# Reading cap counts between the steps of a layer norm, shared by VectorE and ScalarE

## The edit

Reads of bank pair 0 stay on VectorE; reads of pair 1 go to ScalarE, as a sigmoid with slope -64 around the cap. Each pair has its own semaphores. Counts 0 to 8 are read at the steps in `KEEP_AT`, among the steps of the norm, and TensorE's counts stand between its features. Odd features and their scores are copied by VectorE, even ones by ScalarE, and the degrees by both.

```diff
+    STEEP = 64.0
...
+        KEEP_AT = (20, 22, 24, 26, 28, 30, 31, 32, 33)
...
 # tensor
                 if t >= 2:
-                    pe.wait_ge(feat_out, 2 * (t - 1))
+                    pe.wait_ge(feat_out[t % 2], 2 * (t // 2))
...
                     if t >= 1:
-                        pe.wait_ge(kept, 2 * (t - 1) + pair + 1)
+                        pe.wait_ge(kept[pair], t)
...
-                    mm.then_inc(cum_mm, 1)
+                    mm.then_inc(cum_mm[pair], 1)
...
                 if q >= 2:
                     feature_tensor(2 * q - 4)
                     feature_tensor(2 * q - 3)
-            count_tensor(0)
+                    count_tensor(q - 2)
             for t in range(T - 4, T):
                 feature_tensor(t)
+                count_tensor(t - 6)
...
-            for t in range(1, T + 1):
+            for t in range(T - 6, T + 1):
                 count_tensor(t)
...
 # scalar
+            def keep_scalar(t):
+
+                act.wait_ge(cum_mm[1], t + 1)
+                a_.activation(KT[:, t, HALF:N].rearrange("p (b n) -> p b n", b=2), PS[:, 2:4, :], ACT.Sigmoid,
+                              scale=-STEEP, bias=cap_c[:, :], saturate=False).then_inc(kept[1], 1)
+
+            for i in range(FEAT_AT + T):
                 norm_scalar(0, HN0, HT0, i)
...
-                if i >= FEAT_AT:
+                if i >= FEAT_AT and i % 2 == 0:
                     feature_out(i - FEAT_AT)
-            for t in range(LN_STEPS - FEAT_AT, T):
-                feature_out(t)
+                if i in KEEP_AT:
+                    keep_scalar(KEEP_AT.index(i))
+            keep_scalar(9)
             act.wait_ge(srow_mm, 1)
             a_.activation(SROW, PS[:, 6, 0:P], ACT.Copy).then_inc(srow_out, 1)
+            keep_scalar(10)
...
             weights_high(0)
+            for t in range(11, T):
+                keep_scalar(t)
+            act.wait_ge(degb_mm, 2)
+            a_.activation(degb[:, HALF:N].rearrange("p (b n) -> p b n", b=2), PS[:, 2:4, :], ACT.Copy)\
+                .then_inc(degb_cp, 1)
             weights_high(1)
...
-                    if h == 0 and k == 5:
-                        for pair in range(2):
-                            act.wait_ge(degb_mm, pair + 1)
-                            a_.activation(degb[:, pair * HALF:(pair + 1) * HALF].rearrange("p (b n) -> p b n", b=2),
-                                          PS[:, 2 * pair:2 * pair + 2, :], ACT.Copy).then_inc(degb_cp, 1)
 # vector
+            def keep_vector(t):
+
+                sync(cum_mm[0], t + 1)
+                v.tensor_scalar(KT[:, t, 0:HALF].rearrange("p (b n) -> p b n", b=2), PS[:, 0:2, :], CAP + OWN - 0.5,
+                                None, ALU.is_le, saturate=False).then_inc(kept[0], 1)
+
+            def feature_odd(t):
+                sync(feat, t + 1)
...
+                v.tensor_scalar(HF[:, :, t, 0:DH], PS[:, 7, 0:D].rearrange("p (h c) -> p h c", h=H), 1.0 / PR, None,
+                                ALU.mult).then_inc(feat_out[1], 1)
+                v.tensor_scalar(sv[:, :, t], PS[:, 7, D:DC], 1.0 / PR, None, ALU.mult).then_inc(feat_out[1], 1)
...
+                if i >= FEAT_AT and i % 2:
+                    feature_odd(i - FEAT_AT)
+                if i in KEEP_AT:
+                    keep_vector(KEEP_AT.index(i))
...
```

More of the change, by code:

```diff
@@ L156, in gnn_stack_kernel @@
         up_c = sb("up_c", [P, 1], F32)
+        cap_c = sb("cap_c", [P, 1], F32)
         a_sel = sb("a_sel", [P, K, 2 * H], F32)
@@ L196, in wait_layer @@
             eng.wait_ge(ls[k], L * per_layer[k] + n)
-        feat, feat_out, srow_mm, srow_out, srow_st = (sem("feat"), sem("feat_out"), sem("srow_mm"),
-                                                      sem("srow_out"), sem("srow_st"))
+        feat, srow_mm, srow_out, srow_st = sem("feat"), sem("srow_mm"), sem("srow_out"), sem("srow_st")
+        feat_out = [sem("feat_out0"), sem("feat_out1")]
         cmax_l, cmax, tabs_d, tabs_e, tabs = (sem("cmax_l"), sem("cmax"), sem("tabs_d"), sem("tabs_e"), sem("tabs"))
         g_first, g_done, ft_hi, ft_lo = sem("g_first"), sem("g_done"), sem("ft_hi"), sem("ft_lo")
-        cum_mm, kept = sem("cum_mm"), sem("kept")
+        cum_mm, kept = [sem("cum_mm0"), sem("cum_mm1")], [sem("kept0"), sem("kept1")]
         degb_mm, degb_cp, deg_mm, deg_cp, deg_rd = (sem("degb_mm"), sem("degb_cp"), sem("deg_mm"),
@@ L362, in _ @@
             g.memset(up_c[:, :], UP).then_inc(pool_c, 1)
+            g.memset(cap_c[:, :], STEEP * (CAP + OWN - 0.5)).then_inc(pool_c, 1)
             g.memset(brow[:, :], 0.0).then_inc(brow_zero, 1)
-            pool.wait_ge(pool_c, 7)
+            pool.wait_ge(pool_c, 8)
             g.affine_select(out=ident[:, :], in_=ones[:, :], compare_op=ALU.is_equal, fill=0.0, base=0,
@@ L374, in _ @@
                             pattern=[[-1, P]], channel_multiplier=1).then_inc(pool_c, 1)
-            pool.wait_ge(pool_c, 9)
+            pool.wait_ge(pool_c, 10)
             g.affine_select(out=upto[:, :], in_=upto[:, :], compare_op=ALU.is_ge, fill=0.0, base=0,
@@ L389, in _ @@
             pool.wait_ge(tabs_e, 2)
-            pool.wait_ge(feat_out, 2 * T)
+            pool.wait_ge(feat_out[0], T)
+            pool.wait_ge(feat_out[1], T)
             for h in range(1, H):
@@ L597, in _ @@
                     feature_tensor(2 * q - 3)
-            count_tensor(0)
+                    count_tensor(q - 2)
             for t in range(T - 4, T):
                 feature_tensor(t)
-            pe.wait_ge(feat_out, 2 * T)
+                count_tensor(t - 6)
+            pe.wait_ge(feat_out[0], T)
+            pe.wait_ge(feat_out[1], T)
             t_.transpose(PS[:, 6, 0:P], sv[:, 0:H, :].rearrange("p h t -> p (h t)"), ident_f[:, :])\
                 .then_inc(srow_mm, 1)
-            for t in range(1, T + 1):
+            for t in range(T - 6, T + 1):
                 count_tensor(t)
@@ L822, in _ @@
                                   w["l0_a"][side * DH:(side + 1) * DH, :]).then_inc(asel_in, 16)
-            act.wait_ge(pool_c, 7)
+            act.wait_ge(pool_c, 8)
             act.wait_ge(brow_zero, 1)
@@ L830, in feature_out @@
                 a_.activation(HF[:, :, t, 0:DH], PS[:, 6 + t % 2, 0:D].rearrange("p (h c) -> p h c", h=H),
-                              ACT.Copy, scale=1.0 / PR).then_inc(feat_out, 1)
-                a_.activation(sv[:, :, t], PS[:, 6 + t % 2, D:DC], ACT.Copy, scale=1.0 / PR).then_inc(feat_out, 1)
-            for i in range(LN_STEPS):
+                              ACT.Copy, scale=1.0 / PR).then_inc(feat_out[0], 1)
+                a_.activation(sv[:, :, t], PS[:, 6 + t % 2, D:DC], ACT.Copy, scale=1.0 / PR).then_inc(feat_out[0], 1)
+            def keep_scalar(t):
[3 more added lines that the diff above has]
+            for i in range(FEAT_AT + T):
                 norm_scalar(0, HN0, HT0, i)
@@ L1064, in fold_low_0 @@
                 split_low(brow[32:33, D:DC], PS[0:1, 7, 4 * H:6 * H], PR, brow[0:1, D:DC]).then_inc(brow_lo, 1)
[L1066 to L1073, removed]
+            def keep_vector(t):
[4 more added lines that the diff above has]
+                sync(feat, t + 1)
+                if t == 1:
+                    sync(consts, 5)
+                v.tensor_scalar(HF[:, :, t, 0:DH], PS[:, 7, 0:D].rearrange("p (h c) -> p h c", h=H), 1.0 / PR, None,
+                                ALU.mult).then_inc(feat_out[1], 1)
+                v.tensor_scalar(sv[:, :, t], PS[:, 7, D:DC], 1.0 / PR, None, ALU.mult).then_inc(feat_out[1], 1)
+            for i in range(FEAT_AT + T):
                 norm_vector(0, HN0, HT0, i, lambda e, t: e.wait_ge(x_in_s[t // TH], 16))
@@ L1082, in _ @@
                     fold_low_0()
-            for t in range(5):
-                keep(t)
-            sync(feat_out, 2 * T)
+                if i >= FEAT_AT and i % 2:
+                    feature_odd(i - FEAT_AT)
+                if i in KEEP_AT:
+                    keep_vector(KEEP_AT.index(i))
+            sync(feat_out[0], T)
+            sync(feat_out[1], T)
             s_src, s_dst = sv[:, 0:H, :], sv[:, H:2 * H, :]
@@ L1090, in _ @@
             v.tensor_scalar(NEGS, s_dst, -1.0, None, ALU.mult).then_inc(tabs, 1)
-            keep(5)
+            keep_vector(9)
             sync(cmax, 1)
@@ L1097, in _ @@
             v.tensor_scalar(RAT, SCM, 0.8, RATIO_MAX, ALU.mult, ALU.min).then_inc(tabs, 1)
-            keep(6)
+            keep_vector(10)
             sync(tabs_e, 2)
@@ L1102, in _ @@
                                 ALU.mult).then_inc(g_first, 1)
-            keep(7)
             def weights_low(h):
@@ L1109, in weights_low @@
                                 FT[:, h, :, 0].rearrange("p t e c -> p t (e c)"), ALU.subtract).then_inc(ft_lo, 1)
+            keep_vector(11)
             weights_low(0)
-            for t in range(8, 11):
-                keep(t)
+            for t in range(12, T):
+                keep_vector(t)
+            sync(degb_mm, 1)
```

(4 more changed lines are left out.)

## The program it belongs to

```python
h = jnp.maximum(_layernorm(x, axis=-1), 0.0)
x = x + _L0_gnn_ref(h, adj, ...)          # attention, 8 heads
h = jnp.maximum(_layernorm(x, axis=-1), 0.0)
x = x + _L1_gnn_ref(h, adj, ...)          # mean over neighbours, deg = sum(mask)
h = jnp.maximum(_layernorm(x, axis=-1), 0.0)
x = x + _L2_gnn_ref(h, adj, ...)          # the capped one
h = jnp.maximum(_layernorm(x, axis=-1), 0.0)
x = x + _L3_gnn_ref(h, adj, ...)          # five gated steps

# in _L2_gnn_ref, neibor_num = 64
Ab = A > 0
keep = Ab & (jnp.cumsum(Ab.astype(jnp.int32), axis=1) <= neibor_num)
cnt = keep.sum(axis=1, keepdims=True)
nb_mean = (keep @ X) / jnp.maximum(cnt, 1.0)
```

## Where the time went without the edit

| what | us |
|---|---|
| median of 3 runs | 1116.69 (1115.75 to 1121.87) |
| the profiled execution's own time | 1118.71 |
| its span | 1116.9 |
| PE busy in the span | 1037.9 (93%) |
| DVE busy | 657.1 (59%) |
| ACT busy | 471.4 (42%) |
| chain that ended last: PE / DVE / ACT | 76% / 10% / 1% |

### Its profile

One profiled execution on the slowest core, in us unless ns is written; L12 is line 12 of the kernel. 1 busy time (PEld: TensorE's weight loads), 2 busy tenths in 40 slices (PEclk: granted clock), 3 DMA queues, 4 the chain that ended last, 5 costly groups with the idle time before them and its releaser, 6 DMA issues.

```text
span 1116.9 us, 17499 instructions
## 1 busy us (share of the span) xinstructions
PE 1037.9 (93%) x7333; PEld 600.6 (54%) x7333; DVE 657.1 (59%) x1151; ACT 471.4 (42%) x644; POOL 57.9 (5%) x83
## 2 busy tenths in 40 slices
PE   3879988989699999979999999999999999999988
PEld 2528988889534854644444444444444444444435
DVE  5598999999951361492278216841585147702784
ACT  5558688999561161253134013411332123302333
POOL 4022110000000000350000000000000000000000
PEclk9999999999989999999999999999999999999999
DMA  8910101101250040017001100110012001200002
GB/s 151 131 42 2 40 39 54 63 39 42 62 125 1 29 74 8 1 34 193 1 10 29 39 1 1 38 38 1 1 32 45 1 1 20 43 15 1 1 0 77
DMA packets 80920, 42.51 MB, mean 38 GB/s; under 512 B 63941, under 2 KB 77769, under 8 KB 79817
## 3 DMA queue, kind: packets, MB, share of 16 engines
q1 hardware_dynamic: 77768, 37.19, 12.8%
q0 software_dynamic: 2304, 4.20, 3.8%
q10 hardware_dynamic: 768, 0.00, 0.0%
HBM read 35.01 MB, written 4.26 MB: 35 GB/s over the span
## 4 chain that ended last, share of the span: by engine, by line
PE 76%; DVE 10%; issue 2%; ACT 1%; DVEq 0%
PE ps L495 34%; PE ps L726 14%; PE ps L722 14%; PE ps L540 5%; PE ps L638 3%; DVE arena L1200 3%; PE ps L624 3%; DVE arena L1186 2%; DVE arena L1129 2%; PE ps L673 1%; PE ps L803 1%; DVE arena L1170 1%; DVE arena L1176 0%; PE ps L544 0%; PE ps L680 0%
## 5 line engine op out<-in xcount | busy, mean ns | idle before, releaser
L495 PE MATMUL ps<-arena 128*128 128x512 fp8e4 x1792 | 390.9, 380 | 13.6 <-DVE arena L441 13.6
L495 PEld LDWEIGHTS ps<-arena 128*128 128x128 f16 x1792 | 175.7, 98 | 226.9 <-ACT arena L462 14.3
L532 DVE SCALAR_TENSOR_TENSOR arena<-ps,arena 128x512 f16<-128x512 f32 x56 | 38.5, 691 | 263.3 <-ACT arena L526 263.2
L882 ACT ACTIVATE arena<-arena 128x2048 fp8e4<-128x2048 f32 x96 | 183.4, 1988 | 3.0 <-PE ps L638 3.0
L722 PE MATMUL ps<-arena 128*128 128x512 f16 x720 | 175.0, 379 | 0.0
L726 PE MATMUL ps<-arena 128*128 128x512 f16 x720 | 175.0, 379 | 0.0
L526 ACT ACTIVATE arena<-ps 128x512 f16<-128x512 f32 x56 | 33.0, 595 | 268.8 <-PE ps L495 268.8
L638 PE MATMUL ps<-arena 128*128 128x132 f16 x2048 | 127.9, 222 | 18.4 <-DVE arena L1129 11.6
L638 PEld LDWEIGHTS ps<-arena 128*128 128x128 fp8e4 x2048 | 120.3, 98 | 22.7 <-DVE arena L1200 8.9
L1367 DVE SCALAR_TENSOR_TENSOR ps<-degb,vcol,ps 128x512 f32<-128x512 f16 x120 | 89.0, 752 | 60.5 <-PE ps L726 60.3
L726 PEld LDWEIGHTS ps<-arena 128*128 128x128 f16 x720 | 70.5, 98 | 84.9
(11 more groups left out here) (136 smaller groups left out, 787.1 us busy)
## 6 DMA issues: line engine op xcount, KB each, us to landing
arena<-source_scores SPq DMA_DIRECT2D x8, 1024.0 KB, 4.7
arena<-in_adj_t POOLq DMA_DIRECT2D x16, 256.0 KB, 20.4
arena<-in_x SPq DMA_DIRECT2D x2, 1024.0 KB, 7.5
residual<-arena SPq DMA_DIRECT2D x1, 2048.0 KB, 7.7
arena<-residual SPq DMA_DIRECT2D x1, 2048.0 KB, 8.2
out<-arena SPq DMA_DIRECT2D x8, 256.0 KB, 2.1
arena<-arena SPq DMA_TRANSPOSE x112, 2.5
arena<-in_l_r_t SPq DMA_DIRECT2D x3, 256.0 KB, 2.8
```

The lines of the kernel that those rows point to most:

```text
L495: mm = nc.tensor.matmul(PS[:, n, :], HN[:, t, s, k * P:(k + 1) * P], adj[:, t, c * CH:(c + 1) * CH], start=(t == 0 and s == 0), stop=(t == ...
L532: nc.vector.scalar_tensor_tensor(QT[:, 1, k, c * CH:(c + 1) * CH], PS[:, n, :], 1.0 / ST, QT[:, 0, k, c * CH:(c + 1) * CH], ALU.mult, ALU. ...
L882: a_.activation(MS[:, n % NM, :], SBC[h % 2], ACT.Relu, scale=BIG, bias=BIGS[:, h, t:t + 1], saturate=False).then_inc(y_act, 1)
```

## Measured

Slower: a run takes 0.81% more time than it did.

After the change the kernel took 1130.13 us (median of 20 runs, 1124.37 to 1131.63) against 1120.84 us for the kernel before in the same comparisons (20 runs, 1115.16 to 1123.34): the ratio is 1.0081, with a 95% interval of 1.0066 to 1.0096. It is slower by about 9 us.

What follows compares the result with a forecast made beforehand. The prediction took TensorE's start on head 0, at 89.28 us, as what counts: 2 us earlier, less 2 to 3 us of waiting, with 2.6 us back if a table is shared. It expected 1114 us, range 1105 to 1123.

Steps and rivals of the forecast that it cites:

- Reading halves gains little per tile: Counts before head 0: four products, one 1.18 us read and handover chain to 2.3 us a tile against 2.4.
- The loop in the norm costs 4 us a step: Norm: feature, copy, read and count in line take about 4 us a step; features end near 61 us instead of 44.
- Counts end near 83 us: After the features: seven more counts at 2.3 us, score tables and up to two table loads end near 83 us.
- Head 0 starts near 87 us and waits 2 to 3 us: Attention's start: TensorE begins 2 us earlier, near 87 us, then waits 2 to 3 us because no masks are stored.
- the tail: Between the counts' end near 83 us and head 0 near 87 us: degrees, weights and the first mask.
- Everything after that start is unchanged: Stages after TensorE's start on head 0: no change, so only the start's move and head 0's waits count.
- a shared table: ScalarE's table loads: if the sigmoid shares the exponential's table, 2.6 us come back.
- a loop of 5 to 6 us a step: Norm: instead of 4 us a step; start slips past 95 us, time about 1124 us; slower was given 0.19.

## Afterwards

### Why the prediction was wrong

**The main cause.** The change made the kernel 0.81% slower, about 9 us, and what made it slower is that half the reads of the counts went to ScalarE, with copies going to VectorE in exchange. With the counts among the norm's steps and VectorE reading all of them, the kernel was 0.24% faster than before (0.03% to 0.45%); with the reads shared and the counts behind the norm, as before, it was 0.30% slower. A mark in the traces is the moment when TensorE restarts for the second head of the attention (head 1), since the work behind it is the same in all these kernels: 121.76 us before, 117.05 us with VectorE reading all counts among the norm's steps, and 126.27 us after the change. In the profiled executions the late restart is 4.5 of the 8.9 us lost, and the other 4.4 us go to the stages behind it, in which TensorE had a lower clock. Of the 9.2 us between the last two restarts, 5.3 come from one detail of the order, as a run with it swapped shows (restart at 120.93 us): each engine copied a feature before it read the pair of counts that had been ready earlier, so that reads, counts and the next feature stood in one line. Over all runs the swap took the loss from 0.81% to 0.27%. Of the 3.9 us that are left, 3.1 are there when the counts end (last product of a count at 81.09 us with the swap, at 77.98 us with VectorE alone). Table loads are a part of this: with a rectified line in the sigmoid's place and nothing swapped, that product came 2.0 us earlier than after the change, at 84.75 us. What the other steps there cost was not taken apart.

Against the kernel before, head 0 starts late because of what follows the counts. They end 0.4 us earlier after the change (86.72 against 87.11 us), but from that product to the first of head 0 it is 5.8 us, and 2.2 us before: ScalarE's degrees, a weight and the first mask come one after the other there, where masks had been stored up before. To have four masks made ahead of the degrees, by giving four of ScalarE's reads to VectorE, did not bring head 1 forward (126.43 us, or an estimated 1.2 us sooner without a slow stretch early in that execution), so stored masks alone are not shown to be the reason.

**Reading halves gains little per tile: right.** The forecast was 2.3 us a tile instead of 2.4. Where nothing else comes between them, VectorE's reads stand 2.36 us apart and ScalarE's 2.24 us, and VectorE idles 1.13 us in each tile, since this kernel adds to a bank pair only after it has been read.

**The loop in the norm costs 4 us a step: right.** The four tiles from count 5 to count 9 took 15.83 us, which is 4.0 us each, and the last feature was done at 61.9 us for a forecast of 61. The line was the forecast one too: a feature, its copy, a read, a count, the next feature; features followed each other after 3.4, 4.4 and 3.4 us (49.70, 53.10, 57.54 and 60.94 us). What the forecast took for a property of the plan was the order of two instructions: with the read first, these four took 10.15 us.

**Counts end near 83 us: missed, the end is near 87.** The forecast had nine counts read with the last feature at 61 us; the read of the ninth stood behind the copy of that feature and ended at 63.6 us. From there to the end of the counts it took 23.1 us, where the forecast had 22.
**Head 0 starts near 87 us and waits 2 to 3 us: missed in sum.** It started at 92.50 us and waited 0.9 us. Of the 5.5 us by which that start was missed, 3.7 are the counts' end and 1.8 the tail, for which the forecast had 4 us: degrees, weight, mask and its combination follow one another there.

**Everything after that start is unchanged: this is the single term that failed most.** The forecast put it at nothing. Head 1 was 4.5 us late in the profiled execution, where the steps of the forecast add up to about no change, and the later stages then took 4.4 us more, with the same instructions but for one table load that delayed no product. At two restarts with unchanged waits (0.93 and 2.39 us) TensorE fell to the lower of its two speeds after the change (granted clock 0.60 and 0.53 behind them) and not before (1.00), which cost 1.5 and 1.7 us.

The kernel before with a bare delay of 5.4 us at head 1 became 8.9 us slower (5.5 to 12.2 us by its interval), with the same marks in its trace. But the run with the read first, 0.8 us early at head 1, had them as well and ended 3 us slower. From the restart for head 1 to the end it was 995.1 us before, 999.5 after the change, 1000.2 with the delay and 1001.0 with the read first, 997.5 with VectorE reading all counts among the norm's steps, 4.7 us early, but 995.1 again with the reads shared and the counts behind the norm, 2.7 us late. Each of these is one execution, and the kernel before by itself varied by 8 us from run to run. So the lower clock is seen in these traces, and its reason is open: neither a delay at head 1 nor its size tells by how much the later stages slow down.

**The number.** Added up, the forecast's steps give no gain: a start 2 us earlier, and 2 to 3 us of waiting behind it. Its 1114 us lie 2.7 us under the 1116.69 us from which it set out, which only the 2.6 us of a shared table would give. And that median of three runs was low: 20 runs of the kernel before gave 1120.84 us, about 4 us more. The forecast's way to the slower side, a loop of 5 to 6 us a step, did not happen; the kernel became slower by another way.

### What to carry to other kernels

An engine that works its list in order should have the read of a ready buffer ahead of a copy that comes later; here that order alone moved the next stage by 5.3 us. Sharing a serial read between two engines pays little when each bank pair must be read before it is added to: a tile took 2.36 us with VectorE reading both halves, and still 2.36 us for VectorE's half and 2.24 us for ScalarE's with two engines. And it takes from the second engine the idle stretch in which it had worked ahead. Where a change moves a stage by a few microseconds in a program bound by TensorE, compare the granted clock of the later stages too, before the schedule is blamed for the whole difference.

### What the runs showed of the hardware that was not expected

Equal pauses of TensorE did not have equal effects. After 0.93 us of idling the next 39 products took 2.42 us in one kernel and 4.05 us in another, and after 2.39 us the next 224 took 48.51 or 50.19 us. The mean granted clock went with it: the median was 0.988 over 25 runs of the kernel before and 0.982 over 20 runs after the change, and among the runs of the kernel before, 1115.5 us came with 0.992 and 1122.7 us with 0.985.

A sigmoid of 128x1024 out of PSUM with a bias from SBUF took 1.11 us where the forecast had 1.0, and the rectified line in its place the same 1.11 us; VectorE's comparison of the same shape took 1.22 us, or 1.18 us each in an unbroken row of eight.
